# Attention loop of a fused audio-tower layer on one core: both samples' scores in a row, pixel products and outputs half a pair later

## The chip, the cores and the metric

One Trainium2 chip, one of its cores. The metric is the device time of one execution in microseconds (us). TensorE (PE) multiplies matrices into PSUM, VectorE (DVE) and ScalarE (ACT) work elementwise on PSUM and SBUF, GpSimd (POOL) on SBUF, and SyncE (SP) issues transfers. Each engine runs its own instructions strictly in the order in which they are written, and waits on semaphores for the others.

## What is computed

64 samples of 196 tokens with 96 channels go through an attention block that shrinks each sample to 49 tokens, then a retention block and a mixture of experts. Only the first block is touched by the change:

```python
# _L0_tok_ref, B=64, N=196, N_=49, H=12, KD=32, D=64
kv = linear_bn(x, kv_w, ...).reshape(B, N, H, KD + D)
k, v = kv[..., :KD], kv[..., KD:]
q = linear_bn(xs, q_w, ...).reshape(B, N_, H, KD)          # xs: every 2nd row and column of x
attn = einsum('bqhd,bkhd->bhqk', q, k) * scale + bias
attn = softmax(attn, axis=-1)
out = einsum('bhqk,bkhd->bqhd', attn, v).reshape(B, N_, DH)
return linear_bn(hard_swish(out), proj_w, ...)
# h + retention(layernorm(h)), then h + experts(layernorm(h)) follow
```

## The kernel before

The weights are folded so that neither keys nor values are formed for every token. Samples go in pairs, 32 of them: pair i holds sample 2i, called even (b = 0), and 2i+1, called odd (b = 1). Per pair or sample the steps are these, with the function that writes each:

- queries (`q_product`, TensorE, L1080) for both samples, copied to q_t by `copy_q` (ScalarE, L471);
- key side (`g_product`, L1091): the queries times the key weights, into the three banks of s_bank, copied to g_t by `copy_g` (VectorE, L752, two banks) and `copy_g_mid` (ScalarE, L476);
- scores (`s_product`, L1105), five chunks of up to 128 rows (head and query) by 196 tokens, into s_bank;
- `add_bias` (VectorE, L733, also called the take): one chunk each, adds the bias, finds the row's extreme, and so frees the bank; `exps` (ScalarE, L464) takes the exponential and the row's sum; `row_sums` (VectorE, L760) the reciprocal; `normalise_probs` (GpSimd, L380) multiplies;
- `turn_probs` (VectorE, L746), three transpositions per sample, t = 0 to 2, into p_t;
- pixel product (`px_product`, L1120), 28 small matrix products with x_b that add over the tokens in banks 3 to 6, copied to px_t by `copy_px` (ScalarE, L482);
- outputs (`o_product`, L1135), the value weights times px_t, into bank 7 (o_bank), then `relu` (ScalarE, L490) and `hard_swish` (VectorE, L769) into a_t;
- projection (`project`, L1127) of a pair, also into o_bank, and `take_h` (VectorE, L764) into h_all.

The trace shows every float32 product as two TensorE instructions. Several buffers serve more than one step: s_bank is used by queries, key side and scores alike, and banks 3 to 6 by both samples' pixel products.

The order of all this is written by hand, engine by engine, in a function `body` for each of TensorE, VectorE and ScalarE. TensorE's and VectorE's loops hold two bodies per turn, ScalarE's one. TensorE's body of pair i runs: odd scores of pair i; outputs of the odd sample of the pair before; queries of pair i+1; even pixel product; key side of i+1; projection of i-1; even scores of i+1; even outputs; odd pixel product. GpSimd normalises in the order of samples. SP loads the inputs of pair i once the scores (x_t) and the pixel products (x_b) of pair i-2 are done. After the body of pair 30 VectorE makes the first layer-norm moments and inverse roots (L875 to L841) of the next stage, then the last body.

## Time and profile before

| | us |
|---|---|
| median of three runs | 817.86 (816.3 to 820.21) |
| profiled execution | 818.68 |
| its span, first to last instruction | 816.9 |
| of it TensorE busy / its weight loads | 673.8 / 585.5 |
| VectorE / ScalarE / GpSimd busy | 444.7 / 363.2 / 264.2 |

The page gives the busy time of each engine and, in 40 slices, its busy tenths and TensorE's granted clock. The attention loop lies between about 45 and 493 us, the retention block after it to about 600, the experts to the end. A timeline row is start, duration, engine, line, operation and tiles, the count of merged instructions and, in brackets, the idle time before it and what ended it. Since TensorE's instructions overlap, the time that one group costs is read from its start to the start of the next.

### The profile page before, as it was taken

What the parts mean: (1) busy time and instruction counts of PE and PEld (TensorE: products, weight loads), DVE (VectorE), ACT (ScalarE), POOL (GpSimd) and SP (SyncE); (2) the same over time, 40 slices, a digit from 0 to 9 for tenths busy, and PEclk for the clock granted to TensorE, in tenths of its full rate; (3) what the DMA queues carried; (4) which work ended last, traced back from release to release, by engine and by line L of the source; (5) the groups of instructions that cost most, each with busy time, mean ns of one, the idle gap of its engine ahead of it and who ended that gap; (6) DMA issues with size and microseconds to landing.
All of it is one profiled execution on the core that took longest, in us unless ns stands there. A gap on an engine that the chain in (4) does not pass through costs nothing.

```text
span 816.9 us, 28306 instructions
## 1 busy us (share of the span) xinstructions
PE 673.8 (82%) x10694; PEld 585.5 (72%) x10694; DVE 444.7 (54%) x1867; ACT 363.2 (44%) x1103; POOL 264.2 (32%) x457
## 2 busy tenths in 40 slices
PE   4989898989899898989898957899957997767671
PEld 4878787878888888888888844666745776656661
DVE  6566666665656565656565742665535788311110
ACT  1264546464646465555555525655413332132230
POOL 2042323232333323232323210213131110677774
PEclk9999999999999999999999979798856999698986
DMA  8821313131323222222222100000002510255531
GB/s 205 179 69 46 88 43 87 43 87 43 80 50 78 52 72 58 70 59 64 66 61 69 36 1 2 2 3 3 2 2 62 160 31 11 72 118 117 142 65 17
DMA packets 38480, 51.38 MB, mean 63 GB/s; under 512 B 12800, under 2 KB 28591, under 8 KB 38429
## 3 DMA queue, kind: packets, MB, share of 16 engines
q1 hardware_dynamic: 33308, 47.24, 23.0%
q0 software_dynamic: 5120, 3.42, 3.0%
q8 instruction: 37, 0.61, 0.3%
q14 instruction: 15, 0.12, 0.0%
HBM read 45.61 MB, written 5.02 MB: 62 GB/s over the span
## 4 chain that ended last, share of the span: by engine, by line
PE 55%; DVE 21%; issue 8%; POOL 6%; DMA 4%; ACT 3%; DVEq 1%; SPq 1%; POOLq 0%; ACTq 0%
PE psum L1120 17%; PE psum L1105 10%; PE psum L1127 6%; DVE probs L733 5%; DVE p_t L746 3%; PE psum L1135 3%; POOL out_dram L436 3%; PE psum L1091 3%; PE psum L1338 2%; DMA idx_b<-in_idx_dram 2%; DVE a_t L769 1%; PE psum L1470 1%; PE psum L1280 1%; POOL tok L428 1%; PE psum L1304 1%
## 5 line engine op out<-in xcount | busy, mean ns | idle before, releaser
L380 POOL TENSOR_SCALAR probs<-probs,p_rec 128x196 f32<-128x196 f32 (+1 forms) x320 | 132.3, 428 | 317.4 <-DVE p_rec L760 317.4
L464 ACT ACTIVATE probs<-probs,neg_max 128x196 f32<-128x196 f32 (+1 forms) x320 | 143.3, 451 | 100.0 <-DVE neg_max L733 100.0
L1120 PE MATMUL psum<-p_t,x_b 32*97 32x160 f32 (+1 forms) x3584 | 140.9, 300 | 48.5 <-DVE p_t L746 48.5
L1120 PEld LDWEIGHTS psum<-p_t,x_b 32*97 32x97 f32 x3584 | 123.9, 161 | 55.2 <-DVE p_t L746 32.0
L733 DVE CUSTOM_DVE_ANT_0 probs<-psum,bias_neg 128x196 f32<-128x196 f32 (+1 forms) x320 | 97.0, 345 | 59.6 <-PE psum L1105 58.9
L1105 PE MATMUL psum<-x_t,g_t 97*128 97x196 f32 (+1 forms) x640 | 122.6, 340 | 0.7 <-DVE g_t L752 0.7
L1105 PEld LDWEIGHTS psum<-x_t,g_t 97*128 97x128 f32 (+1 forms) x640 | 102.9, 185 | 8.3 <-issue 6.1
L746 DVE STREAM_TRANSPOSE p_t<-probs 128x448 f32<-128x448 f32 (+1 forms) x192 | 99.1, 542 | 0.9
L482 ACT COPY px_t<-psum 97x640 f32<-97x640 f32 x64 | 44.3, 692 | 104.9 <-PE psum L1120 104.9
L752 DVE COPY g_t<-psum 97x392 f32<-97x392 f32 x64 | 33.2, 561 | 80.6 <-PE psum L1091 80.6
L1135 PEld LDWEIGHTS psum<-px_t,v_aug 97*64 97x64 f32 x1536 | 50.0, 137 | 18.8 <-issue 18.2
L464 ACT ACTIVATION_READ_ACCUMULATOR probs<-probs,neg_max 128x1 f32 (+1 forms) x320 | 60.9, 190 | 0.0
L1135 PE MATMUL psum<-px_t,v_aug 97*64 97x49 f32 x1536 | 58.0, 225 | 1.3 <-ACT px_t L482 0.9
L436 POOL DMA_INDIRECT out_dram<-y,idx_all x32 | 49.4, 1545 | 21.0 <-DMA out_dram<-y,idx_all 9.4
L1127 PE MATMUL psum<-proj,a_t 128*98 128x128 f32 x384 | 50.2, 281 | 1.1 <-DVE a_t L769 1.1
L1039 DVE TENSOR_TENSOR y<-psum,b 98x128 f32<-98x128 f32 x32 | 7.8, 286 | 76.8 <-PE psum L1470 59.3
L1127 PEld LDWEIGHTS psum<-proj,a_t 128*98 128x98 f32 x384 | 43.4, 166 | 4.5 <-DVE a_t L769 1.2
L428 POOL DMA_INDIRECT tok<-prob_rows,idx_all x32 | 32.8, 1025 | 29.0 <-DVE idx_all L1017 19.6
L1459 PE MATMUL psum<-tok_t,w 128*128 128x196 f32 x128 | 31.8, 403 | 7.8 <-ACT tok_t L640 7.8
L399 POOL TENSOR_SCALAR rows<-h_all,rstd,nmr 98x128 f32<-98x128 f32 x32 | 13.9, 448 | 74.1 <-DVE nmr L841 74.1
L1470 PE MATMUL psum<-w,ehid 128*98 128x128 f32 x256 | 34.8, 295 | 1.3 <-DVE y L1039 0.7
L1470 PEld LDWEIGHTS psum<-w,ehid 128*98 128x98 f32 x256 | 34.3, 186 | 1.9 <-issue 0.9
(207 smaller groups left out, 1016.3 us busy)
## 6 DMA issues: line engine op xcount, KB each, us to landing
x_b<-in_x_b_dram SPq DMA_DIRECT2D x128, 169.8 KB, 3.3
w<-in_w_dram SPq DMA_DIRECT2D x32, 256.0 KB
x_t<-in_x_t_dram SPq DMA_DIRECT2D x32, 147.0 KB, 2.7
idx_b<-in_idx_dram SPq DMA_DIRECT2D x7, 525.2 KB
prob_rows<-rows SPq DMA_DIRECT2D x1, 1764.0 KB
out_dram<-out_g SPq DMA_DIRECT2D x8, 196.0 KB
x_s<-in_x_s_dram SPq DMA_DIRECT2D x32, 36.8 KB, 3.1
b<-in_b_dram SPq DMA_DIRECT2D x16, 49.0 KB
```

The source lines that it names most:

```text
L380: ins = nc.gpsimd.tensor_scalar(probs[0:m, kp, c, 0:N], probs[0:m, kp, c, 0:N], p_rec[0:m, kp, c:c + 1], 0.0, ALU.mult, ALU.add)
L428: nc.gpsimd.indirect_dma_start(out=tok[e % RING][s][:], out_offset=None, in_=prob_rows, in_offset=bass.IndirectOffsetOnAxis(ap=idx_all[:, ...
L436: nc.gpsimd.indirect_dma_start(out=out, out_offset=bass.IndirectOffsetOnAxis(ap=idx_all[:, e // EG, s, e % EG:e % EG + 1], axis=0), in_=y[ ...
L464: nc.scalar.activation(probs[0:m, kp, c, 0:N], probs[0:m, kp, c, 0:N], ACT.Exp, bias=neg_max[0:m, kp, c:c + 1], scale=-1.0, accum_out=p_su ...
L482: nc.scalar.copy(px_t[:, b, :].rearrange("p (c r x) -> p c r x", c=CH, r=RB), psum[0:CA, 3:3 + RB, 0:CH * SQ].rearrange("p r (c x) -> p c ...
L733: ins = nc.vector.tensor_tensor_reduce(out=probs[0:m, kp, c, 0:N], in0=s_bank[c // 2][0:m, (c % 2) * N:(c % 2 + 1) * N], in1=bias_neg[0:m, ...
L746: nc.vector.transpose(p_t[b][0:m, 2 * t:n, :].rearrange("p c k -> p (c k)"), probs[0:m, b, 2 * t:n, :].rearrange("p c k -> p (c k)")).then ...
L1105: ins = nc.tensor.matmul(s_bank[c // 2][0:m, (c % 2) * N:(c % 2 + 1) * N], g_t[:, b, c * CR:c * CR + m], x_t[p][:, b * N:(b + 1) * N], sta ...
L1120: ins = nc.tensor.matmul(px_bank[r][0:CA, 0:n * SQ], x_b[p][SQ * r:SQ * (r + 1), b, j, :], p_t[b][SQ * r:SQ * (r + 1), 0:n, j * SQ:(j + 1) ...
L1127: ins = nc.tensor.matmul(o_bank[0:T2, 0:D], a_t[p][:, c, :], proj[:, c, :], start=(c == 0), stop=(c == DH // 128 - 1))
L1135: ins = nc.tensor.matmul(o_bank[lo:lo + VD, (h // 2) * NQ:(h // 2 + 1) * NQ], v_aug[:, h, :], px_t[:, b, h * NQ:(h + 1) * NQ], start=True, ...
L1470: ins = nc.tensor.matmul(bank[3][0:TH, s * D:(s + 1) * D], ehid[p % 2][:, c, s * TH:(s + 1) * TH], w2[p][:, c, :], start=(c == 0), stop=(c ...
```

## The change

Each engine's `body` is written in another order, and the calls before and after the loops follow. TensorE's body of pair j now runs: even pixel product of pair j-1; even scores of j; projection of j-2; four of the five odd score chunks of j; even outputs of j-1; odd pixel product of j-1; queries of j+1; fifth odd score chunk; odd outputs of j-1; key side of j+1. The first body has only scores, queries and key side, the second no projection, and behind the last body the products and outputs of pair 31 are written out. VectorE and ScalarE follow the same order. `q_product` loses an argument that was not used.

```diff
@@ -489,24 +489,24 @@
             act.wait_ge(a_ready, k)
         nc.scalar.activation(o_u[:], o_bank[:, 0:6 * NQ], ACT.Relu, bias=three[:, 0:1]).then_inc(u_ready, 1)
 
-    def body(i, first=False, last=False):
-        exps(2 * i + 1, 1, range(0, 2))
+    def body(j, first=False, second=False, last=False):
         if not first:
-            relu(2 * i - 1)
-        exps(2 * i + 1, 1, range(2, 3))
+            copy_px(2 * j - 2, 0)
+            exps(2 * j, 0)
+        exps(2 * j + 1, 1, range(0, 1))
+        if not first:
+            relu(2 * j - 2, second)
+        exps(2 * j + 1, 1, range(1, 2))
+        if not first:
+            copy_px(2 * j - 1, 1)
         if not last:
-            copy_q(i + 1)
-        exps(2 * i + 1, 1, range(3, CH))
-        copy_px(2 * i, 0)
+            copy_q(j + 1)
+        exps(2 * j + 1, 1, range(2, 4))
         if not last:
-            copy_g_mid(i + 1)
-            exps(2 * i + 2, 0, range(0, 1))
-        relu(2 * i, first)
-        if not last:
-            exps(2 * i + 2, 0, range(1, 2))
-        copy_px(2 * i + 1, 1)
-        if not last:
-            exps(2 * i + 2, 0, range(2, CH))
+            copy_g_mid(j + 1)
+        if not first:
+            relu(2 * j - 1)
+        exps(2 * j + 1, 1, range(4, CH))
@@ -523,10 +523,13 @@
         nc.scalar.copy(proj[:, 3 * a:3 * a + 3, :], m_bank[a][:, 0:384].rearrange("p (c e) -> p c e", c=3)).then_inc(weights_copied, 1)
     exps(0, 0)
     body(0, first=True)
-    with act.Fori(1, NP - 1) as i:
-        body(i)
+    body(1, second=True)
+    with act.Fori(2, NP - 1) as j:
+        body(j)
     body(NP - 1, last=True)
-    relu(2 * NP - 1)
+    for b in range(2):
+        copy_px(2 * NP - 2 + b, b)
+        relu(2 * NP - 2 + b)
@@ -770,32 +773,35 @@
                                        in1=o_bank[:, 0:6 * NQ].rearrange("p (c q) -> p c q", c=6),
                                        op0=ALU.min, op1=ALU.mult).then_inc(a_ready, 1)
 
-    def body(i, p, first=False, last=False):
-        add_bias(2 * i + 1, 1, first=first, chunks=range(0, 2))
-        row_sums(2 * i, 0, 1)
-        turn_probs(2 * i, 0, 0, first=first)
-        add_bias(2 * i + 1, 1, chunks=range(2, 4))
-        row_sums(2 * i, 0, 2)
-        turn_probs(2 * i, 0, 1)
-        add_bias(2 * i + 1, 1, chunks=range(4, 5))
+    def body(j, p, first=False, last=False):
+        add_bias(2 * j + 1, 1, first=first, chunks=range(0, 1))
+        row_sums(2 * j, 0, 1)
+        add_bias(2 * j + 1, 1, chunks=range(1, 3))
+        row_sums(2 * j, 0, 2)
+        turn_probs(2 * j, 0, 0, first=first)
+        add_bias(2 * j + 1, 1, chunks=range(3, 4))
+        turn_probs(2 * j, 0, 1)
+        row_sums(2 * j + 1, 1, 0)
         if not first:
-            hard_swish(2 * i - 1, 1 - p, 1)
-        row_sums(2 * i + 1, 1, 0)
-        turn_probs(2 * i, 0, 2)
-        row_sums(2 * i + 1, 1, 1)
-        row_sums(2 * i + 1, 1, 2)
+            hard_swish(2 * j - 2, 1 - p, 0)
+        add_bias(2 * j + 1, 1, chunks=range(4, CH))
+        turn_probs(2 * j, 0, 2)
+        turn_probs(2 * j + 1, 1, 0, first=first)
         if not last:
-            copy_g(i + 1, 0)
-            copy_g(i + 1, 2)
+            copy_g(j + 1, 0)
+            copy_g(j + 1, 2)
         if not first:
-            take_h(i - 1)
-        for t in range(3):
-            turn_probs(2 * i + 1, 1, t, first=first)
+            hard_swish(2 * j - 1, 1 - p, 1)
+        row_sums(2 * j + 1, 1, 1)
         if not last:
-            add_bias(2 * i + 2, 0)
-        hard_swish(2 * i, p, 0)
+            add_bias(2 * j + 2, 0)
+        row_sums(2 * j + 1, 1, 2)
+        turn_probs(2 * j + 1, 1, 1)
         if not last:
-            row_sums(2 * i + 2, 0, 0)
+            row_sums(2 * j + 2, 0, 0)
+        if not first:
+            take_h(j - 1)
+        turn_probs(2 * j + 1, 1, 2)
 
     norms = [0]
 
@@ -880,7 +886,8 @@
         moments(i + 2, mean_var1)
         root(i)
     body(NP - 1, 1, last=True)
-    hard_swish(2 * NP - 1, 1, 1)
+    for b in range(2):
+        hard_swish(2 * NP - 2 + b, 1, b)
@@ -1136,24 +1143,26 @@
                                    start=True, stop=True)
         ins.then_inc(o_ready, 1)
 
-    def body(i, p, first=False, last=False):
-        s_product(2 * i + 1, 1, p)
+    def body(j, p, first=False, second=False, last=False):
         if not first:
-            pe.wait_ge(a_ready, 2 * i - 1)
-            o_product(2 * i - 1, 1)
+            px_product(2 * j - 2, 0, 1 - p, j - 1, first=second)
+            s_product(2 * j, 0, p, j)
+        if not first and not second:
+            project(j - 2, p)
+        s_product(2 * j + 1, 1, p, chunks=range(0, 4))
+        if not first:
+            if not second:
+                pe.wait_ge(h_copied, j - 1)
+            o_product(2 * j - 2, 0)
+            px_product(2 * j - 1, 1, 1 - p, j - 1)
         if not last:
-            q_product(i + 1, 1 - p)
-        px_product(2 * i, 0, p, i, first=first)
+            q_product(j + 1, 1 - p)
+        s_product(2 * j + 1, 1, p, chunks=range(4, CH))
+        if not first:
+            pe.wait_ge(a_ready, 2 * j - 1)
+            o_product(2 * j - 1, 1)
         if not last:
-            g_product(i + 1)
-        if not first:
-            project(i - 1, 1 - p)
-        if not last:
-            s_product(2 * i + 2, 0, 1 - p, i + 1)
-        if not first:
-            pe.wait_ge(h_copied, i)
-        o_product(2 * i, 0)
-        px_product(2 * i + 1, 1, p, i)
+            g_product(j + 1)
@@ -1200,12 +1209,17 @@
     s_product(0, 0, 0, 0, chunks=range(4, CH))
     pe.wait_ge(weights_copied, 6)
     body(0, 0, first=True)
-    body(1, 1)
+    body(1, 1, second=True)
     with pe.Fori(1, NP // 2 - 1) as j:
         body(2 * j, 0)
         body(2 * j + 1, 1)
     body(NP - 2, 0)
     body(NP - 1, 1, last=True)
+    px_product(2 * NP - 2, 0, 1, NP - 1)
+    project(NP - 2, 0)
+    pe.wait_ge(h_copied, NP - 1)
+    o_product(2 * NP - 2, 0)
+    px_product(2 * NP - 1, 1, 1, NP - 1)
     pe.wait_ge(a_ready, 2 * NP - 1)
     o_product(2 * NP - 1, 1)
     project(NP - 1, 1)
```

On TensorE inside the loop, before: the end of the odd scores (L1105), outputs (L1135), queries (L1080), then the even pixel product (L1120). ISA and REGISTER_ALU rows are waits and their register arithmetic.

```order
L1104 REGISTER_ALU
L1105 MATMUL psum<-x_t,g_t 76x196
L1142 REGISTER_ALU
L1135 MATMUL psum<-px_t,v_aug 64x49 x12
L1073 ISA
L1077 ISA
L1080 MATMUL psum<-x_s,wq_t 96x98 x4
L1112 ISA
L1114 ISA
L1120 MATMUL psum<-p_t,x_b 97x160 x3
```

After, on TensorE at the same place: L1127 is now the line of the pixel product, L1087 queries, L1112 scores, L1142 outputs, L1098 key side. The rows stand right behind the odd pixel product, and the last is the start of the next even one.

```order
L1080 ISA
L1084 ISA
L1087 MATMUL psum<-x_s,wq_t 96x98 x4
L1111 REGISTER_ALU
L1112 MATMUL psum<-x_t,g_t 76x196
L1142 MATMUL psum<-px_t,v_aug 64x49 x12
L1092 REGISTER_ALU
L1094 REGISTER_ALU
L1098 MATMUL psum<-q_t,k_aug 97x98 x12
L1119 ISA
L1121 ISA
L1127 MATMUL psum<-p_t,x_b 97x160 x3
```

Between queries and even pixel product there was nothing; now the fifth score chunk, the odd outputs and the key side stand there.

On VectorE inside the loop, before: from the reciprocal of the even sample's last chunk (L760) over the turns (L746) of the even sample and the take of the last odd chunk (L733) to the even sample's last turn, 96x224.

```order
L760 RECIPROCAL p_rec<-p_sum 76x1
L741 REGISTER_ALU
L746 STREAM_TRANSPOSE p_t<-probs 128x448
L731 REGISTER_ALU
L733 ISA probs,neg_max<-psum,bias_neg 76x196
L733 ISA neg_max 76x1
L769 SCALAR_TENSOR_TENSOR a_t<-o_u,psum 128x6x49
L759 ISA
L760 RECIPROCAL p_rec<-p_sum 128x2
L741 REGISTER_ALU
L746 STREAM_TRANSPOSE p_t<-probs 96x224
```

After, on VectorE at the same place, from the even sample's second turn on: L749 turn, L763 reciprocal, L772 hard-swish, L736 take, L755 copy of g_t.

```order
L749 STREAM_TRANSPOSE p_t<-probs 128x448
L762 ISA
L763 RECIPROCAL p_rec<-p_sum 128x2
L772 SCALAR_TENSOR_TENSOR a_t<-o_u,psum 128x6x49
L734 REGISTER_ALU
L736 ISA probs,neg_max<-psum,bias_neg 76x196
L736 ISA neg_max 76x1
L744 REGISTER_ALU
L749 STREAM_TRANSPOSE p_t<-probs 96x224
L749 STREAM_TRANSPOSE p_t<-probs 128x448
L754 REGISTER_ALU
L755 COPY g_t<-psum 97x4x2x49 x2
```

The last even turn still stands behind the take of the last odd chunk, and behind it the first odd turn now comes ahead of the copies of g_t.

## Rows read from the trace of the kernel before

**Rows 1.** The page, parts 1 and 2: TensorE's share, and its granted clock.

```profile
PE 673.8 (82%) x10694; PEld 585.5 (72%) x10694; DVE 444.7 (54%) x1867; ACT 363.2 (44%) x1103; POOL 264.2 (32%) x457
...
PEclk9999999999999999999999979798856999698986
```

**Rows 2.** TensorE's waits, 86 to 445 us: us in total, times, longest.

```profile
PE psum L1120 <- DVE p_t L746: 34.0, 26, 1.4
```

**Rows 3.** Timeline, TensorE, one pair: start, duration, instruction [idle before].

```profile
302.78 1.93 PE L1105 MATMUL psum<-x_t,g_t 97*128 97x196 f32 x10
304.64 0.91 PE L1135 MATMUL psum<-px_t,v_aug 97*64 97x49 f32 x24
305.47 0.92 PE L1080 MATMUL psum<-x_s,wq_t 97*96 97x98 f32 x8
307.61 2.15 PE L1120 MATMUL psum<-p_t,x_b 32*97 32x160 f32 x56 [1.22 <-DVE p_t L746]
309.59 0.86 PE L1091 MATMUL psum<-q_t,k_aug 32*97 32x98 f32 x24
310.38 1.55 PE L1127 MATMUL psum<-proj,a_t 128*98 128x128 f32 x12
311.77 1.82 PE L1105 MATMUL psum<-x_t,g_t 97*128 97x196 f32 x10
313.52 0.91 PE L1135 MATMUL psum<-px_t,v_aug 97*64 97x49 f32 x24
314.36 2.15 PE L1120 MATMUL psum<-p_t,x_b 32*97 32x160 f32 x56
316.44 1.93 PE L1105 MATMUL psum<-x_t,g_t 97*128 97x196 f32 x10
```

**Rows 4.** The same timeline, rows of VectorE and ScalarE.

```profile
303.90 0.36 DVE L733 CUSTOM_DVE_ANT_0 probs<-psum,bias_neg 128x196 f32<-128x196 f32 x1 [1.91 <-PE psum L1105]
...
306.47 0.31 DVE L733 CUSTOM_DVE_ANT_0 probs<-psum,bias_neg 76x196 f32<-76x196 f32 x1
...
306.56 0.47 ACT L471 COPY q_t<-psum 96x392 f32<-96x392 f32 x1
...
306.73 0.07 DVE L733 DVE_READ_ACCUMULATOR2_ANT neg_max<- 76x1 f32 x1
...
307.18 0.38 DVE L746 STREAM_TRANSPOSE p_t<-probs 96x224 f32<-96x224 f32 x1
...
310.50 1.04 DVE L752 COPY g_t<-psum 97x392 f32<-97x392 f32 x2 [2.39 <-PE psum L1091]
...
316.58 0.69 ACT L482 COPY px_t<-psum 97x640 f32<-97x640 f32 x1 [1.16 <-PE psum L1120]
```

**Rows 5.** Windows: PE, PEld, DVE, ACT, POOL busy (x), clock, DMA share, GB/s.

```profile
86.00:99.84 13.84, 12.44 (x224) 11.31 (x225) 8.56 (x38) 7.72 (x28) 4.33 (x11) 1.00 0.27 67
...
182.30:196.00 13.70, 13.68 (x221) 12.71 (x222) 6.77 (x31) 5.76 (x21) 3.38 (x9) 0.88 0.14 36
```

**Rows 6.** Timeline, the loop's start and its end.

```profile
45.51 2.15 PE L1120 MATMUL psum<-p_t,x_b 32*97 32x160 f32 x56 [1.17 <-DVE p_t L746]
...
458.62 2.15 PE L1120 MATMUL psum<-p_t,x_b 32*97 32x160 f32 x56 [1.10 <-DVE p_t L746]
...
466.58 0.09 DVE L875 MEMSET var<- 98x40 f32 x1
...
474.77 0.36 DVE L733 CUSTOM_DVE_ANT_0 probs<-psum,bias_neg 128x196 f32<-128x196 f32 x1
...
478.27 4.06 PE L1120 MATMUL psum<-p_t,x_b 32*97 32x160 f32 x56 [8.06 <-DVE p_t L746]
...
488.30 0.69 ACT L482 COPY px_t<-psum 97x640 f32<-97x640 f32 x1 [2.13 <-PE psum L1120]
...
489.13 0.91 PE L1135 MATMUL psum<-px_t,v_aug 97*64 97x49 f32 x24 [0.91 <-ACT px_t L482]
```

**Rows 7.** Line L380, 100 to 440 us: duration ns min/median/max.

```profile
L380 POOL TENSOR_SCALAR probs<-probs,p_rec x245: 425/428/434, 99.9 to 439.7; 128x196 f32<-128x196 f32 x99, 76x196 f32<-76x196 f32 x24
```

More of the change, by code:

```diff
@@ L1069, in loaded, with q_product @@
                     return 16 * n * (i // 2 + 1) if isinstance(i, int) else 8 * n * (i - p) + 16 * n
-                def q_product(i, p, first=False, second=False):
+                def q_product(i, p, first=False):
                     pe.wait_ge(xt_in[p], loaded(i, p, 2))
```

## The prediction, made before the run

> **What bounds the kernel now.** I read the page's shares first, then who waited for whom inside the attention loop, then the timeline of one pair, then the windows. On the page TensorE is the busiest engine by far, 82% of the span, and its granted clock is at 9 tenths or more in the first 23 of 40 slices, so in the loop it runs at its upper level, 2.4 GHz [rows 1]. The loop over 32 pairs takes more than half of the span: the pixel product of sample 0 starts at 45.51 us, that of sample 60 at 458.62 us [rows 6]. These are 30 pairs in 413.11 us, 13.77 us each.
>
> Inside it TensorE waits at one place only: before the pixel product, for the last turned probabilities, 26 times in 26 pairs, 34.0 us, 1.31 us each [rows 2]. Rows 3 lay out one pair on TensorE. Reading start to start: scores of the odd sample 1.86 us (302.78 to 304.64), outputs 0.83, queries 0.92 (by its own length, since the wait stands behind it), wait 1.22, pixel product of the even sample 1.98, key side (L1091) 0.79, projection 1.39, scores of the next even sample 1.75, outputs 0.84, pixel product of the odd sample 2.08. That is 13.66 us, 12.44 of work and 1.22 of wait; the window of another pair gives the same 12.44 [rows 5]. So the loop is bound by TensorE's work plus one stall, and the stall comes from VectorE's chain: it can begin to take the odd scores only at 303.90, 1.12 us after they start, and its last turn of the even sample starts at 307.18, ends at 307.56, and the product starts at 307.61 [rows 3, 4]. Taking five score chunks and making three turns is done while TensorE has only outputs and queries (1.75 us) to put beside it.
>
> **The change part by part.** No arithmetic instruction is added or removed; all the work of a pair stays, as do the DMAs. What moves is where each piece stands on TensorE, VectorE and ScalarE. GpSimd's and SP's programs stay as they are, but SP's x_b load waits for a pixel product that now comes half a pair later.
>
> Step 1, TensorE's work per pair. In the new order, from the start of pixel product 2j-2: that product 2.08 (a full-height product follows it, as after the odd one today), even scores 1.75, projection 1.39, four of five odd score chunks 4 x 0.37 = 1.49 (1.86 / 5 = 0.37), outputs 0.83, pixel product 2.08, queries 0.92, last chunk 0.37, outputs 0.83, key side 0.79 [rows 3]. Their starts are 0, 2.08, 3.83, 5.22, 6.71, 7.54, 9.62, 10.54, 10.91, 11.74, and the pair ends at **12.53 us**. Bounds: 12.34 if the two new joints cost nothing and the queries' 0.92 shrinks to their pitch once work follows, which is 0.1 below today's 12.44; 12.7 if each of the split scores' two joints costs the 0.1 that separates 2.08 from 1.98. I take 12.53, by the rows of today's joints.
>
> Step 2, whether anything waits if TensorE runs like that. Each wait is checked against the timetable.
> - The key side needs VectorE's take of the last odd chunk. That chunk starts at 10.54. Today the first take starts 1.12 after the scores, with two chunks done; with one chunk that is 0.75, so 11.29. The take and its accumulator read last from 306.47 to 306.80, 0.33 [rows 4], and a hand-over to TensorE costs 0.05. Ready at 11.67, needed at 11.74: **0.07 to spare**, the tightest place.
> - The key side needs also the copy of the queries: today it starts 1.09 after them (305.47 to 306.56) and takes 0.47, and ScalarE's hand-over to TensorE is 0.14 (copy 488.30 for 0.69, product 489.13) [rows 3, 4, 6]. 9.62 + 1.70 = 11.32 against 11.74: 0.42 to spare.
> - The second outputs need the copy of the pixel product: today it starts 2.22 after it (314.36 to 316.58), 0.69 long, plus 0.14. 7.54 + 3.05 = 10.59 against 10.91: 0.32 to spare.
> - The next even pixel product needs the last turn of its sample, behind the last take on VectorE: 11.29 + 0.26 + 0.38 + 0.05 = 11.98 against 12.53 [rows 4], 0.5 to spare. This is the stall of today; it has gone because the product stands behind the outputs and the key side instead of right behind the queries.
> - The odd pixel product at 7.54 needs the last turn of sample 2j-1. VectorE begins to take the even scores at 2.08 + 1.12 = 3.20 and has its five chunks, 0.28 each, by about 4.8, since the last chunk is written at 3.8; then comes a turn twice as wide as the 0.38 one, to 5.5, the take of h behind the projection that ends at 5.22, and the last turn: an estimate of 6.2 from rows 3 and 4, so 1.3 to spare.
> - The even scores need g_t. The copies start 0.91 after the key side and take 1.04 (309.59, 310.50) [rows 3, 4]: 11.74 + 1.95 = 13.69, which is 1.16 into the next pair, against 2.08: 0.9 to spare.
>
> The other engines have room: in 13.84 us VectorE is busy 8.56, ScalarE 7.72, GpSimd 4.33 [rows 5], all far below 12.53. What is queued behind VectorE's new wait for the last chunk (from about 9.3 to 11.3) are the last even turn, the first odd turn, the g copies and a hard-swish; all are counted above or needed only in the next pair. For SP, the x_b load of a pair is released at 9.62 of one body and used at 0 of the body after next, 15.4 us later (2 x 12.53 - 9.62), about as long ahead as today: released at the end of one body, used in the body after next, after its queries.
>
> Step 3, the loop. From pixel product 0 to pixel product 60 it was 413.11. After: the first pair has no projection, 12.53 - 1.39 = 11.14, and 29 pairs at 12.53 are 363.4, together 374.5. Gain **38.6 us**. In this 413.11 lies one pair at a lowered clock: the window from 182.30 has 0.88 granted, which is a stretch at the lower level, 1.2 GHz, and TensorE busy 13.68 instead of 12.44 [rows 5], so about 1.3 us of the gain rests on that not happening again.
>
> Step 4, the ends. At the start TensorE puts the first key side (0.79) ahead of pixel product 0, where it now waits 1.17 [rows 6]; the new order's own waits there (the first takes are late in both) leave it between 0.4 sooner and 1.0 later. I take 0.3 later. At the end VectorE has a block of layer-norm work between its last two bodies, from 466.58 to 474.77, and TensorE idles 8.06 us behind it and resumes at 478.27 [rows 6]. That block stays and the idle stays. But VectorE reaches it 7.96 us after pixel product 60 starts (458.62) today, and in the new timetable right after the last odd turn, at about 6.2: 1.8 sooner. Behind the block both orders have the same chain of turn, product, copy, outputs, swish and projection left; one more output product (0.83) sits there in the new order and fewer scores: 0, with 1 us either way. Ends together: gain 1.5.
>
> Sum: 38.6 + 1.5 = 40.1 us. The profiled execution took 818.68 us (span 816.9 and 1.8 around it): 818.7 - 40.1 = 778.6. The median of the three runs is 817.86, 0.8 below; the profiled one's lowered pair is of that size, so I leave 778.6 as it is.
>
> TensorE's clock is 2.4 GHz in the loop with stalls of 1.2 to 1.4 us, and went down once, at 182.3, and after the idle of 8.06 us [rows 2, 5, 6]. The Trainium skill ("TensorE: Matmul & The Clock Gate", HAM oscillation) says that idle gaps make the gate fall back and that matmul kernels pay for the return each time. By that rule fewer gaps could only help, and by at most the one dip. The trace agrees as to the long idle (the product at 478.27 takes 4.06 us instead of 2.15).
>
> **The rivals.**
> (A) Forecast: every stall in the loop goes, 12.34 to 12.7 per pair: (12.34 - 12.53) x 30 = -6 and +5, so 772 to 784.
> (B) The stall is replaced by a smaller one at the key side. It has 0.07 to spare; each 0.1 us more in TensorE to VectorE to TensorE costs 0.1 x 30 = 3 us. For it: the single-chunk hand-over doesn't occur in the trace. Against it: the 1.12 is measured with a queue wait included. At 0.2 to 0.7 us of stall: 784 to 799.
> (C) The stall moves whole: some ring that I have not seen closes at 13.6 to 13.9 as today's does, within 0.5% of now: 814 to 822. For it: three in-order queues were reordered at once. Against it: the busiest of the others has 4 us of room.
> (D) Slower. The pixel products run at the lower clock now that TensorE never pauses. The product at 182.3 shows the price: that pair's work rose by 1.24. If both products of a pair fell, 2 x 1.24 = 2.5 more, the pair is 15.0, and 30 x (15.0 - 13.77) = 37 us more, 856. It decides from one product per pair. Against it: 12.44 of 13.84 us busy and a clock of 1.00 in the pairs around it [rows 5].
> (E) Slower too: GpSimd is stretched by VectorE, which now works beside it more. Its ten normalisations last 425 to 434 ns with a median of 428, whether VectorE turns at the time or waits [rows 7], 4.3 us a pair. They would bound the pair at 13.77 only if each took 3.2 times as long. At 3.5 times, 15.0 us a pair: about 855. The Trainium skill ("GPSIMD Engine Reference", Specifications) says that GpSimd shares its SBUF interfaces with VectorE and contends with some of its instructions; the spread of 9 ns speaks against it here.
>
> **How the numbers follow.** A 0.77, B 0.12, C 0.04, D 0.04, E 0.01, others between 799 and 814, 0.02. A measurement of this kernel tells about 0.5% (4 us) from no change. Faster: A, B and the others, 0.91. Same: C, 0.04. Slower: D and E, 0.05. The range has A whole and the nearer half of B: 772 to 791.
>
> **What would show it.** The waits of TensorE for the turned probabilities (34.0 us in 26 pairs) gone from the loop, and pixel product 0 to 60 in about 375 us. TensorE busy 12.4 to 12.6 of 12.5. VectorE's wait for scores at the last odd chunk about 2 us. The 8 us idle near the end still there, about 7. A wait at the key side for the takes would be B; a clock below 1.00 in many windows, D; normalisations over 0.5 us, E.

## The result, and the profile after

The changed kernel takes **770.64 us** (median of 4 runs, 766.91 to 773.01) beside 817.11 us for the kernel before in the same series: a ratio of 0.940, 95% interval 0.936 to 0.944. Faster, as forecast, but by 46.5 us and not by 39 to 40. The time is 1.4 us below the low end of the range, so the prediction missed. The profiled execution took 770.14 us (span 768.3), the one before 818.68: 48.5 us between the two.

The page of after, TensorE's share and granted clock, which answer to [rows 1]:

```profile
PE 669.8 (87%) x10694; PEld 584.8 (76%) x10694; DVE 442.9 (58%) x1867; ACT 372.6 (49%) x1103; POOL 264.8 (34%) x457
...
PEclk9999999999999999999999797978658997798886
```

TensorE has nearly the same busy time (669.8 against 673.8 us) in a shorter span, and its share rises from 82% to 87%. The granted clock is as high in the first 22 slices as before. The dip at 182.3 us of the kernel before [rows 5] isn't there.

The list of TensorE's waits between 60 and 420 us, which answers to [rows 2], is empty: not one stall is left in the loop. One pair on TensorE, timeline with start, duration and instruction [idle before]; it answers to [rows 3]:

```profile
285.33 2.15 PE L1127 MATMUL psum<-p_t,x_b 32*97 32x160 f32 x56
287.42 0.92 PE L1087 MATMUL psum<-x_s,wq_t 97*96 97x98 f32 x8
288.17 0.49 PE L1112 MATMUL psum<-x_t,g_t 97*76 97x196 f32 x2
288.60 0.91 PE L1142 MATMUL psum<-px_t,v_aug 97*64 97x49 f32 x24
289.43 0.85 PE L1098 MATMUL psum<-q_t,k_aug 32*97 32x98 f32 x21
290.05 0.35 PE L1127 MATMUL psum<-p_t,x_b 32*97 32x128 f32 x1
290.12 0.26 PE L1098 MATMUL psum<-q_t,k_aug 32*97 32x98 f32 x3
290.20 2.07 PE L1127 MATMUL psum<-p_t,x_b 32*97 32x160 f32 x55
292.20 1.93 PE L1112 MATMUL psum<-x_t,g_t 97*128 97x196 f32 x10
293.96 1.48 PE L1134 MATMUL psum<-proj,a_t 128*98 128x128 f32 x12
295.28 1.49 PE L1112 MATMUL psum<-x_t,g_t 97*128 97x196 f32 x8
296.70 0.91 PE L1142 MATMUL psum<-px_t,v_aug 97*64 97x49 f32 x24
297.54 2.15 PE L1127 MATMUL psum<-p_t,x_b 32*97 32x160 f32 x56
```

From the odd pixel product (285.33) to the next one (297.54) are 12.21 us. No row has an idle time behind it. (The record at 290.05 stands ahead of the last three products of the key side, so TensorE's records are there not quite in the order in which the kernel has them.) The window of that pair, against the first of [rows 5] (PE, PEld, DVE, ACT, POOL busy, clock, DMA share, GB/s):

```profile
285.33:297.54 12.21, 12.21 (x229) 11.16 (x225) 8.38 (x39) 7.89 (x26) 4.16 (x11) 1.00 0.31 72
```

TensorE is busy 12.21 of 12.21 us, where it was 12.44 of 13.84. So two things changed: the wait of 1.22 to 1.4 us went, and the work itself shrank by 0.2 us a pair, with the same instructions. The second was not in the prediction; its "12.53 us" is above both figures. Pairs alternate between 12.20 and 12.31, and over the loop the mean is 12.25. The longer ones hold the branch of TensorE's two-pair loop, behind which the first pixel product doesn't slip in among the last key-side products (as it does at 290.05 above).

What VectorE and ScalarE do in that stretch, beside [rows 4]:

```profile
287.56 0.69 ACT L482 COPY px_t<-psum 97x640 f32<-97x640 f32 x1 [1.09 <-PE psum L1127]
...
288.37 0.48 ACT L471 COPY q_t<-psum 96x392 f32<-96x392 f32 x1
...
288.86 0.36 DVE L736 CUSTOM_DVE_ANT_0 probs<-psum,bias_neg 76x196 f32<-76x196 f32 x1 [1.74 <-PE psum L1112]
...
289.14 0.93 DVE L749 STREAM_TRANSPOSE p_t<-probs 96x224 f32<-96x224 f32 x2
```

VectorE now waits 1.74 us for the last odd chunk, which it takes 0.69 after that chunk's start, and TensorE's key side starts at 289.43, right behind. VectorE's longest wait in total, 60 to 420 us (us in total, times, longest):

```profile
DVE probs L736 <- PE psum L1112: 91.2, 58, 1.8
```

Before, TensorE waited 34.0 us for VectorE in 26 pairs [rows 2]; now it waits for nothing. VectorE waited for TensorE in both orders: some 101 us in these 360 us after, or 3.5 a pair, and some 130 us before, or 5.0 a pair. So VectorE had idle time enough in the old order too; what held TensorE was where in the pair VectorE's turns stood, as the first experiment shows. The loop's start, its end and the end block, which answer to [rows 6]:

```profile
46.28 2.11 PE L1127 MATMUL psum<-p_t,x_b 32*97 32x160 f32 x55
...
412.63 2.07 PE L1127 MATMUL psum<-p_t,x_b 32*97 32x160 f32 x55
...
418.60 0.09 DVE L881 MEMSET var<- 98x40 f32 x1
...
429.66 1.52 PE L1142 MATMUL psum<-px_t,v_aug 97*64 97x49 f32 x24 [7.07 <-DVE a_t L772]
431.12 4.06 PE L1127 MATMUL psum<-p_t,x_b 32*97 32x160 f32 x56
...
444.84 0.29 DVE L767 TENSOR_TENSOR h_all<-psum,proj_shift 98x128 f32<-98x128 f32 x1 [1.47 <-PE psum L1134]
```

Where the 48.5 us are, by the two profiled executions: up to pixel product 0 the new kernel is 0.77 later (46.28 against 45.51). From pixel product 0 to 60 it takes 366.35 instead of 413.11, a gain of **46.8**. From there to the start of the last take of h it takes 32.21 instead of 34.10, a gain of 1.9. Behind that it takes 0.7 less. -0.8 + 46.8 + 1.9 + 0.7 is 48.6, the difference but for rounding. The miss of about 8 us is all in the loop.

### The profile page after: what moved, and what is told of

Same layout as the page of the kernel before. It is cut to its first block, busy times and chain, and to the rows that moved or that the text cites. A ratio compares the mean times of both kernels' runs of the same rounds, so it can differ in the third digit from the quotient of the medians.

```text
span 768.3 us, 28350 instructions
## 1 busy us (share of the span) xinstructions
PE 669.8 (87%) x10694; PEld 584.8 (76%) x10694; DVE 442.9 (58%) x1867; ACT 372.6 (49%) x1103; POOL 264.8 (34%) x457
## 4 chain that ended last, share of the span: by engine, by line
PE 69%; DVE 11%; POOL 6%; issue 5%; DMA 3%; ACT 3%; SPq 1%; POOLq 0%; DVEq 0%; ACTq 0%
PE psum L1127 17%; PE psum L1112 15%; PE psum L1142 7%; PE psum L1134 5%; PE psum L1098 4%; PE psum L1087 3%; POOL out_dram L436 3%; PE psum L1352 2%; POOL tok L428 2%; PE psum L1484 2%; DMA idx_b<-in_idx_dram 2%; PE psum L1294 2%; PE psum L1318 1%; PE psum L1473 1%; PE psum L1241 1%
## 5 line engine op out<-in xcount | busy, mean ns | idle before, releaser
L380 POOL TENSOR_SCALAR probs<-probs,p_rec 128x196 f32<-128x196 f32 (+1 forms) x320 | 132.9, 428 | 270.8 <-DVE p_rec L763 270.8
L736 DVE CUSTOM_DVE_ANT_0 probs<-psum,bias_neg 128x196 f32<-128x196 f32 (+1 forms) x320 | 103.4, 353 | 107.9 <-PE psum L1112 94.4
L1127 PE MATMUL psum<-p_t,x_b 32*97 32x160 f32 (+1 forms) x3584 | 141.0, 297 | 0.0
L1112 PE MATMUL psum<-x_t,g_t 97*128 97x196 f32 (+1 forms) x640 | 128.0, 341 | 0.0
L1127 PEld LDWEIGHTS psum<-p_t,x_b 32*97 32x97 f32 x3584 | 124.1, 161 | 1.9
L1112 PEld LDWEIGHTS psum<-x_t,g_t 97*128 97x128 f32 (+1 forms) x640 | 101.7, 185 | 7.3 <-issue 6.3
L749 DVE STREAM_TRANSPOSE p_t<-probs 128x448 f32<-128x448 f32 (+1 forms) x192 | 102.9, 547 | 1.7 <-POOL probs L380 1.5
L1142 PEld LDWEIGHTS psum<-px_t,v_aug 97*64 97x64 f32 x1536 | 50.6, 139 | 24.5 <-issue 16.5
L1142 PE MATMUL psum<-px_t,v_aug 97*64 97x49 f32 x1536 | 58.6, 226 | 8.4 <-DVE a_t L772 7.1
L1134 PE MATMUL psum<-proj,a_t 128*98 128x128 f32 x384 | 47.7, 274 | 1.1 <-DVE a_t L772 1.1
L1134 PEld LDWEIGHTS psum<-proj,a_t 128*98 128x98 f32 x384 | 45.7, 166 | 2.2 <-DVE a_t L772 1.2
L755 DVE COPY g_t<-psum 97x392 f32<-97x392 f32 x64 | 33.2, 561 | 12.9 <-PE psum L1098 12.9
L1484 PE MATMUL psum<-w,ehid 128*98 128x128 f32 x256 | 38.0, 313 | 1.3 <-DVE y L1046 0.7
L1484 PEld LDWEIGHTS psum<-w,ehid 128*98 128x98 f32 x256 | 37.6, 202 | 1.9 <-issue 0.9
L490 ACT ACTIVATE o_u<-psum,three 128x294 f32<-128x294 f32 x64 | 32.5, 508 | 12.7 <-PE psum L1142 12.7
```

Of the source, the lines that this page charges most:

```text
L380: ins = nc.gpsimd.tensor_scalar(probs[0:m, kp, c, 0:N], probs[0:m, kp, c, 0:N], p_rec[0:m, kp, c:c + 1], 0.0, ALU.mult, ALU.add)
L736: ins = nc.vector.tensor_tensor_reduce(out=probs[0:m, kp, c, 0:N], in0=s_bank[c // 2][0:m, (c % 2) * N:(c % 2 + 1) * N], in1=bias_neg[0:m, ...
L749: nc.vector.transpose(p_t[b][0:m, 2 * t:n, :].rearrange("p c k -> p (c k)"), probs[0:m, b, 2 * t:n, :].rearrange("p c k -> p (c k)")).then ...
L1112: ins = nc.tensor.matmul(s_bank[c // 2][0:m, (c % 2) * N:(c % 2 + 1) * N], g_t[:, b, c * CR:c * CR + m], x_t[p][:, b * N:(b + 1) * N], sta ...
L1127: ins = nc.tensor.matmul(px_bank[r][0:CA, 0:n * SQ], x_b[p][SQ * r:SQ * (r + 1), b, j, :], p_t[b][SQ * r:SQ * (r + 1), 0:n, j * SQ:(j + 1) ...
L1134: ins = nc.tensor.matmul(o_bank[0:T2, 0:D], a_t[p][:, c, :], proj[:, c, :], start=(c == 0), stop=(c == DH // 128 - 1))
```

## The experiments

Two theories of the miss were set against each other. **W**: the work of a pair was over-counted out of [rows 3], above all in the queries' 0.92, which stand there in front of a wait, so that their length holds a pipeline end that following work covers. Then any order without waits gets near 12.27 us a pair. **N**: the new neighbours are what shortens the groups, and the old order without its stall would need its 12.44. Beside them stood the question what the stall hung on, and what bounds the new kernel.

**The old order, VectorE's body reordered alone.** TensorE's and ScalarE's programs are those of before; the first even turn goes ahead of the odd takes, the reciprocal of the last even chunk ahead of the third take, and the last even turn ahead of the fifth take, of the hard-swish and of the odd row sums.

```diff
+                    turn_probs(2 * i, 0, 0, first=first)
...
-                    turn_probs(2 * i, 0, 0, first=first)
+                    row_sums(2 * i, 0, 2)
...
-                    row_sums(2 * i, 0, 2)
...
+                    turn_probs(2 * i, 0, 2)
...
+                    row_sums(2 * i + 1, 1, 0)
...
-                    row_sums(2 * i + 1, 1, 0)
-                    turn_probs(2 * i, 0, 2)
```

> The old kernel with VectorE's order alone changed: the even sample's first turn ahead of the odd takes, its second and third ahead of the fifth take, the hard-swish behind them. No work is left out. Theory W: the old stall is VectorE's order and not TensorE's, so most of 1.31 us goes with this small edit. The third turn then waits for exponentials (to 304.95 in the timeline of before), reciprocal, and GpSimd 0.83 + 0.43, so the pixel product could start 0.6 to 0.9 us sooner: 30 x 0.75 = 22 us, 795. Rival T (TensorE's order needed): takes and turns only trade places and the product waits as before, 812 to 817.

Measured: 791.86 us, ratio 0.965 (0.959 to 0.971). TensorE's waits in the loop, 80 to 420 us, and VectorE's:

```profile
PE psum L1120 <- DVE p_t L746: 12.5, 26, 0.6
...
DVE p_t L746 <- POOL probs L380: 33.0, 27, 1.2
```

The stall fell from 1.31 to 0.48 us a pair and the pair from 13.77 to 12.92. So 29 us (820.85 to 791.86) of the some 46 are to be had without TensorE's order being touched. What is left is no longer VectorE's amount of work, as it now waits itself, 1.2 us a pair, for GpSimd's normalisation before it can turn. In the old order the chain take, exponential, normalisation, turn has to fit beside outputs and queries; the new order gives it half a pair. The work here is still 12.92 - 0.48 = 12.44.

**The same with a short normalisation** (it leaves out three quarters of the columns of the normalisation, and one of GpSimd's instructions takes 310 ns instead of 428).

```diff
-ins = nc.gpsimd.tensor_scalar(probs[0:m, kp, c, 0:N], probs[0:m, kp, c, 0:N], ...
+ins = nc.gpsimd.tensor_scalar(probs[0:m, kp, c, 0:N // 4], probs[0:m, kp, c, 0:N // 4], ...
```

> The old order on TensorE and ScalarE, with the stall before the even pixel product taken away: VectorE turns the even sample's probabilities ahead of the odd takes, and GpSimd normalises only the first quarter of each chunk (that part of the computation is left out). Theory W (work): TensorE's work per pair is the same in both orders once nothing waits, because the queries' 0.92 us held 0.17 of pipeline end that shows only in front of a wait: 12.44 - 0.17 = 12.27 us per pair, 817.1 - 30 x (13.77 - 12.27) = 772 us. Rival N (neighbours): the new order's pairs of neighbours are cheaper by themselves, so the old order without the stall stays at 12.44 us per pair, 777 us. In both no wait of the pixel product for the turns in the loop.

Measured: 793.9 us, ratio 0.968 (0.961 to 0.974), a pair of 12.92 and 12.5 us of stall in 26 pairs, all as in the kernel above. It didn't remove the stall and so says nothing on W or N. Both of its forecasts, 772 and 777, missed. VectorE's wait ahead of the first turn is a little shorter, 80 to 420 us:

```profile
DVE p_t L746 <- PE psum L1120: 26.6, 27, 1.0
```

The profile names another releaser here, the odd pixel product, but the kernel has the turn wait for an earlier product, and in one pair of either run the turn starts 0.12 us behind the end of GpSimd's instructions (286.86 + 0.84 and 287.82 in the run before; 287.16 + 0.59 and 287.87 here). The wait is still the normalisation's, 0.25 shorter, and TensorE's stall stays. So the length of the normalisation isn't what sets the stall here: the two last turns come right behind the third and fourth takes, and these behind the reciprocal, which waits for the last exponential.

**The old order, freed further.** All three even turns stand ahead of the third odd take, and the normalisation covers 8 columns (the rest is left out; 270 ns an instruction instead of 428). The lines below are VectorE's part.

```diff
-                    add_bias(2 * i + 1, 1, chunks=range(4, 5))
+                    turn_probs(2 * i, 0, 2)
+                    add_bias(2 * i + 1, 1, chunks=range(2, CH))
+                    row_sums(2 * i + 1, 1, 0)
```

> The old order on TensorE with the stall taken away altogether: VectorE makes all three turns of the even sample ahead of the third odd take, and GpSimd normalises only 8 columns of each chunk (the rest of that step is left out). The two runs before still stalled 0.39 us. Theory W (work): 12.44 - 0.17 (queries' end, bare only in front of a wait) = 12.27 us per pair and 817 - 45 = 772 us, as good as the new order's 770.6. Rival N (neighbours): 12.44 per pair, 777 us: the new order would be cheaper on TensorE by itself.

Measured: 780.88 us, ratio 0.951 (0.945 to 0.958), 12.58 us a pair. TensorE's waits in the loop are small but there:

```profile
PE psum L1119 <- DVE p_t L746: 3.0, 13, 0.2
```

The pairs without a wait in the list are on its edge too: in one of them the turns end at 283.49 and the product starts at 283.55, 0.96 after the queries (282.59), more than their own 0.92. So this order doesn't separate the theories either.

**The old order with no normalisation at all** (GpSimd's normalisation is left out, the turns wait for the exponentials; VectorE's order as in the kernel above).

```diff
-                            ins = nc.gpsimd.tensor_scalar(...)
-                        ins.then_inc(norm_done, 1)
+                        pool.sem_inc(norm_done, 1)
...
-                    dve.wait_ge(norm_done, 3 * k + t + 1)
+                    dve.wait_ge(exp_done, CH * k + min(2 * t + 2, CH))
```

> The old order on TensorE; VectorE makes the even sample's turns ahead of the third odd take, as in the run before, and GpSimd's normalisation is left out whole, so the turns wait for the exponentials alone and are done before the queries end. Now no wait can be left ahead of the pixel product. Theory W (work): the pair goes to 12.44 - 0.17 = 12.27 us, since queries with work right behind them take 0.75 us of TensorE and not 0.92; 771 to 773. Rival N (neighbours): it stays at 12.44 to 12.48 as in the run before, 776 to 779, and the new order is cheaper by its neighbours.

Measured: 772.2 us (771.32 to 776.33), ratio 0.942 (0.935 to 0.949). TensorE has no wait in the loop and a pair takes 12.37 us, (414.38 - 68.02) / 28. Its timeline:

```profile
285.05 2.15 PE L1115 MATMUL psum<-p_t,x_b 32*97 32x160 f32 x56
287.13 1.93 PE L1100 MATMUL psum<-x_t,g_t 97*128 97x196 f32 x10
288.99 0.91 PE L1130 MATMUL psum<-px_t,v_aug 97*64 97x49 f32 x24
289.83 0.92 PE L1075 MATMUL psum<-x_s,wq_t 97*96 97x98 f32 x8
290.68 2.15 PE L1115 MATMUL psum<-p_t,x_b 32*97 32x160 f32 x56
292.66 0.86 PE L1086 MATMUL psum<-q_t,k_aug 32*97 32x98 f32 x24
293.44 1.55 PE L1122 MATMUL psum<-proj,a_t 128*98 128x128 f32 x12
294.83 1.82 PE L1100 MATMUL psum<-x_t,g_t 97*128 97x196 f32 x10
```

This separates the theories, and **both hold in part**. With work behind them the queries cost 0.85, not 0.92: 0.07 is W's share, the pipeline end that lies bare only in front of a wait. The other rows are those of before (1.86, 0.84, 1.98, 0.78, 1.39), so neither the missing normalisation nor VectorE's order changed them, and the pair is 12.37, where W had 12.27 and N 12.44. The 0.12 from there to the 12.25 of after is N's: the order of the groups. The time, 772.2, lies in W's 771 to 773 by luck: some 3.6 of its 46.1 us against the profiled kernel before were gained outside pixel products 0 to 60.

**The new order with the queries computed twice**, to price them where they stand now.

```diff
-                    for c in range(HCH):
+                    for c in [*range(HCH), *range(HCH)]:
```

> The new order with the queries' four products made twice. It prices one set of queries with work on both sides. Theory W: 0.75 us each, so the pair goes from 12.25 to 13.00 and the kernel gains 31 x 0.75 = 23 us in time, 793 to 794. My prediction's term: 0.92 each, 31 x 0.92 = 28.5, 799. If VectorE's take of the last chunk or the copies bound the new order too, less than 0.75 would show, since they have room behind the longer queries.

Measured: 792.89 us, 22.3 more than after (measured in another series), or 0.72 for each of 31 sets. The trace gives nearly the same for one pair:

```profile
286.34 1.60 PE L1087 MATMUL psum<-x_s,wq_t 97*96 97x98 f32 x16
287.78 0.49 PE L1112 MATMUL psum<-x_t,g_t 97*76 97x196 f32 x2
```

Sixteen products hold TensorE for 1.44 us, eight for 0.75: the second set adds 0.69. The duration column says 1.60 and 0.92, so it overstates what a group costs by its end of 0.16 to 0.17. Its second set stands among queries, so it holds neither a joint nor an end; 0.92 would have given 799. The step that took 0.92 is refuted by a run of its own.

**The odd scores in one piece**, all five chunks before the even outputs.

```diff
-                    s_product(2 * j + 1, 1, p, chunks=range(0, 4))
+                    s_product(2 * j + 1, 1, p)
...
-                    s_product(2 * j + 1, 1, p, chunks=range(4, CH))
```

> The new order with the five odd score chunks in one piece ahead of the even outputs, instead of four there and the fifth behind the queries. Theory W: TensorE's work stays (1.42 + 0.43 = 1.85 against 1.86 in one piece), nothing waits as the key side has more time for the last take: within 2 us of the new kernel, 769 to 773. Rival J (joints): each joint between unlike groups costs about 0.1 us; one joint fewer gives 3 us less, 767. Rival K (key side): the key side or the last even turn did bind in part, so taking the last chunk early gives more than 3 us.

Measured: 774.42 us, ratio 0.944 (0.938 to 0.950), 12.40 a pair ((404.40 - 57.25) / 28): 0.15 worse than split. None of the three forecasts held. The time alone would not tell it from after; the period in the trace does, and the timeline shows why:

```profile
285.64 1.82 PE L1112 MATMUL psum<-x_t,g_t 97*128 97x196 f32 x10
287.39 0.91 PE L1142 MATMUL psum<-px_t,v_aug 97*64 97x49 f32 x24
...
288.23 2.15 PE L1127 MATMUL psum<-p_t,x_b 32*97 32x160 f32 x56
...
290.31 0.92 PE L1087 MATMUL psum<-x_s,wq_t 97*96 97x98 f32 x8
290.45 0.69 ACT L482 COPY px_t<-psum 97x640 f32<-97x640 f32 x1 [1.09 <-PE psum L1127]
...
291.29 0.91 PE L1142 MATMUL psum<-px_t,v_aug 97*64 97x49 f32 x24
```

Queries to outputs is 0.98 instead of 0.75. The outputs now come right behind the queries and have to wait for the copy of the pixel product: 290.45 + 0.69 + 0.14 = 291.28. Product to outputs is 3.06 us, the 3.05 of the prediction's third check. Against these 0.23 us the five chunks in one piece cost 1.75 (285.64 to 287.39), 0.10 less than 1.42 and 0.43 apart: rival J's joint is there too, but smaller than the wait. So the split earns its place: the last chunk's 0.43 us stand where TensorE would wait for that copy.

**Is VectorE a bound of the new kernel?** An extra transposition of 96x448, about 0.6 us, in each of VectorE's bodies, the same edit in the new and in the old order.

```diff
+                    nc.vector.transpose(bias_t[0:96].rearrange("p h q -> p (h q)")[:, 0:448], bias_neg[0:96].rearrange(...)[:, 0:448])
```

> The new kernel with one more transposition of 96x448 (about 0.6 us of VectorE, on idle data) in each VectorE body behind the even sample's second turn. Theory W: VectorE no longer sets the pair (it waits 1.74 us a little later for the last odd chunk), so the time stays at 770.6 within 2 us. Rival V (VectorE still sets it): up to 32 x 0.6 = 19 us more, 790.

In the new order: 772.01 us, ratio 0.940 (0.933 to 0.947), and exactly 12.25 us a pair. TensorE still waits for nothing; VectorE's own waits give way (80 to 400 us, where after has 85.1 us in 53 waits):

```profile
DVE probs L736 <- PE psum L1113: 71.0, 53, 1.6
```

The 14.1 us less are 0.54 a pair, nearly the whole of the 0.6 that one extra transposition lasts.

> The old kernel with the same extra transposition at the same place, in VectorE's chain between the odd scores and the even sample's last turn. Theory W: it is on the path, so nearly all of it shows: 32 x 0.55 = 17 to 19 us more than 817. If it shows nothing, the old stall was not VectorE's chain.

In the old order: 849.64 us, ratio 1.034 (1.028 to 1.041), some 30 us more where 17 to 19 were expected. Half of it is the longer chain: a pair of 14.27 us instead of 13.77, 15 us over 30 pairs. The other half is the clock: a pair in which it falls is about 1.7 us longer. Page, timeline and two windows:

```profile
PEclk9969999999999999999999997888875899698896
```

```profile
92.38 2.15 PE L1121 MATMUL psum<-p_t,x_b 32*97 32x160 f32 x56 [1.74 <-DVE p_t L746]
```

```profile
92.38:106.74 14.36, 12.44 (x225) 11.31 (x225) 8.87 (x39) 7.54 (x26) 4.32 (x11) 1.00 0.26 64
107.00:121.00 14.00, 13.85 (x224) 12.70 (x216) 7.18 (x31) 6.18 (x21) 3.44 (x9) 0.88 0.19 48
```

The granted clock fell to its lower level, 1.2 GHz, ten times in the loop (at about 107, 138, 182, 226, 257, 315, 346, 404, 435 and 479 us), against once in the kernel before and never in after. In the second window TensorE was busy 13.85 us where the first has 12.44: the same instructions, slower. So 0.6 us on VectorE cost the old order 1 us a pair and the new order nothing.

**The end block spread over the last bodies.** TensorE's one remaining idle time, 7.07 us, is behind the layer-norm block on VectorE. Here its four pieces stand one by one ahead of the last four bodies.

```diff
+                moments(0, mean_var1)
+                body(NP - 4, 0)
+                root(-2)
+                body(NP - 3, 1)
+                moments(1, mean_var1)
+                body(NP - 2, 0)
+                root(-1)
...
-                for i in range(-2, 0):
-                    moments(i + 2, mean_var1)
-                    root(i)
```

> The new kernel with VectorE's block of layer-norm work (8.2 us in one piece ahead of the last body) cut into four pieces of 1.3, 2.8, 1.3 and 2.8 us ahead of the last four bodies. Nothing is left out. Theory W: each piece finds some room in VectorE's waits (about 3 us per pair), so TensorE's idle of 7.07 us and the lowered clock behind it (the product at 431.12 took 4.06 us instead of 2.15) mostly go: 5 to 8 us less, 763 to 766. Rival P (pieces cost as before): each piece delays the turns that the next pixel product needs and the sum stays, 769 to 771.

Measured: 764.53 us, ratio 0.932 (0.926 to 0.938), as expected. Two small waits are in place of the long one:

```profile
398.61 0.91 PE L1145 MATMUL psum<-px_t,v_aug 97*64 97x49 f32 x24 [0.86 <-DVE a_t L772]
...
424.34 0.91 PE L1145 MATMUL psum<-px_t,v_aug 97*64 97x49 f32 x24 [1.96 <-DVE a_t L772]
425.18 2.15 PE L1130 MATMUL psum<-p_t,x_b 32*97 32x160 f32 x56
```

The product behind them takes 2.15 us, where after has 4.06 behind its 7.07 us of idle: the clock isn't at its lower level there, which is part of the gain.

**The same pieces two pairs earlier**, so that each has a whole pair to be absorbed.

```diff
-                with dve.Fori(1, NP // 2 - 1) as j:
+                with dve.Fori(1, NP // 2 - 3) as j:
...
+                moments(0, mean_var1)
+                body(NP - 6, 0)
+                root(-2)
+                body(NP - 5, 1)
+                moments(1, mean_var1)
+                body(NP - 4, 0)
+                root(-1)
```

> As the spread norms, with the four pieces two bodies earlier (ahead of pairs 26 to 29), so that none stands right ahead of the last bodies. In the run before, one root piece still cost TensorE 0.86 us of idle and the one ahead of the last body 1.96. If a piece in the middle costs what room it lacks: two pieces x 0.86 and no 1.96, 1 to 2 us less than 764.5, 762.5 to 763.5. If all pieces cost the same wherever they stand: no difference, 764.5.

Measured: **762.93 us** (761.69 to 763.08), ratio 0.929 (0.923 to 0.936), the lowest median of all. It doesn't show that the earlier place is better: the run before had 0.926 to 0.938 on another chip, and the intervals overlap. Up to 425 us four waits are left, of 0.87, 0.35, 0.87 and 0.42 us; the first and the last:

```profile
374.64 0.91 PE L1147 MATMUL psum<-px_t,v_aug 97*64 97x49 f32 x24 [0.87 <-DVE a_t L772]
...
424.70 0.91 PE L1147 MATMUL psum<-px_t,v_aug 97*64 97x49 f32 x24 [0.42 <-ACT px_t L482]
```

**The changed kernel once more**, beside the last two.

> The changed kernel once more, on the same chip as the two above, as their measure: 769 to 772.

Measured: 772.74 us (771.81 to 775.65), ratio 0.943 (0.936 to 0.950), 0.7 us above what was expected and 2.1 above the first measurement. On this chip the kernel before took 819.99, so the gain is 47.2 us, and still above the forecast. In its window TensorE is again busy from end to end:

```profile
284.63:296.83 12.20, 12.20 (x229) 11.15 (x225) 8.37 (x39) 7.89 (x26) 4.17 (x11) 1.00 0.29 72
```

So the old order freed of all waits (772.2) comes as near to it as the intervals can tell. Pixel product 0 to 60 takes 370.6 us there (43.81 to 414.38): 42.5 of the 46.8 us that after gains in that stretch. About nine tenths of what the new order brings is the stall's going, and it brings it without leaving out the normalisation.

## Why the prediction missed

**What bounds the kernel** was read rightly. One stall, for the last turned probabilities, held back a TensorE-bound loop; the change removed it whole, and rival A's mechanism ("every stall in the loop goes") is what happened. B, C, D and E didn't (GpSimd's normalisations still last 428 ns). D's fear, that the clock gives way when TensorE never pauses, came out the other way round: the granted clock is 1.00 in the window that is busy 12.21 of 12.21 us.

**Step 1 failed: "the pair ends at 12.53 us".** It measured 12.25, and 0.28 x 30 is 8.4 us, the size of the whole miss: with 12.25 the same sum gives 770.2. How far outside its range the time fell is less certain than that: the same kernel took 770.64 and, in a later series, 772.74, while the pairs of both traces agree. The term by term comparison, start to start (pair at 285.33):

| term | step 1 | measured | what the runs showed |
|---|---|---|---|
| odd pixel product | 2.08 | 2.09 | |
| queries | 0.92 | 0.75 | 0.07 is the end that only a wait lays bare, 0.10 the neighbour (0.85 ahead of a pixel product, 0.75 ahead of a score chunk) |
| last odd chunk | 0.37 | 0.43 | with the other four 1.85, as 1.86 before |
| even outputs | 0.83 | 0.83 | |
| key side | 0.79 | 0.69 to 0.79 | the next pixel product overlaps its end, except behind the loop's branch; 0.69 is what the 2.77 from 289.43 to 292.20 leave if the product takes 2.08 |
| even pixel product | 2.08 | 2.08 | |
| even scores | 1.75 | 1.76 | |
| projection | 1.39 | 1.32 | it follows scores now, where the key side preceded it |
| four odd chunks | 1.49 | 1.42 | |
| outputs | 0.83 | 0.84 | |

The largest term is the queries, 0.17 of the 0.28. The working chose their own duration "since the wait stands behind it". That is how long the row lasts in front of a wait, and the wrong price where work follows. The same text had noted that the value would shrink to the pitch, but put that into the bound alone. The bound failed too: 12.34 was taken as "0.1 below today's 12.44", but the queries' 0.17 alone lead from 12.53 to 12.36, and the projection's and key side's neighbours were not thought of, though 2.08 beside 1.98 for the same pixel product had shown that a neighbour is worth 0.1. Hence the range of A ended at 772.

**Step 2 held in all its checks.** The key side's margin is 0.16 (last take 288.86 + 0.36 and 0.05 of hand-over against 289.43), where 0.07 was foreseen: the take starts 0.69 after its chunk, not 0.75, and the key side 1.26 after it, not 1.20. The queries' copy ends 0.44 ahead with its hand-over (288.37 + 0.48 + 0.14 against 289.43; foreseen 0.42). The copy of the pixel product has 0.21 (287.56 + 0.69 + 0.14 against 288.60; foreseen 0.32), less because the queries are shorter, and the run with unsplit scores shows that this is a real edge. The last even turn has 0.5 and the last odd turn 1.3, both as foreseen, and the copies of g_t 0.7 (foreseen 0.9).

**Step 3** (374.5 us from product 0 to 60) took over the error of step 1: 366.35. The dip of the clock went, as assumed, but it had been read too small. In the chain that ended last of the kernel before (start, duration):

```profile
182.32 3.48 PE psum L1120 x50
...
197.64 2.15 PE psum L1120 x50
```

These two even pixel products are 15.32 us apart, where an undisturbed pair has 13.66. The dip cost 1.7 us and not 1.3: the window from 182.30 to 196.00 ends before the pair does. Rival D's price, worked out from 1.24, was too small for the same reason.

**Step 4** was right at the end and mis-sized at the start. VectorE reaches its block 5.97 us after pixel product 60 (foreseen 6.2), and the end gains 1.9 (foreseen 1.8); the idle behind it is 7.07 ("about 7"). Pixel product 0 starts 0.8 later and not the 0.3 taken, within the bound of 1.0. From the first scores to it the new order takes 9.33 instead of 8.15, 1.2 more; 0.4 comes back since the first scores start that much earlier.

## What to carry to other kernels

Price a group by the distance to the next start, and take it from a place where work stands behind it; the duration of a group in front of a wait holds a pipeline end (0.07 to 0.17 us here) that vanishes with the wait. In a loop that one engine bounds, give each hand-over half a period in the order of issue instead of making the other engines faster: the extra 0.6 us on VectorE cost nothing after and 30 us before. And when a stall is small, look for one-off idle of the same engine: here the 7 us behind the end block was worth some 10 us more (772.74 to 762.93 on one chip) with an edit of a few lines. A cheap trial pays as well: VectorE's order alone had 29 of the some 46 us.

## What the runs showed of the hardware

In these few traces regular short idling goes with a lower clock. With 1.22 to 1.4 us of idle a pair the granted clock fell once in the loop; with 1.74 to 1.92 us it fell ten times and cost about as much as the longer stall itself; with 0.6 us or less, never between pixel products 2 and 60. Whether the clock is at its upper level at pixel product 0 is another matter, and not one of the order: the new kernel's took 2.2 us in one trace and 3.7 in the other. The Trainium skill ("TensorE: Matmul & The Clock Gate", A second HAM failure mode: psum-queue depth-cycling) tells of a kernel in which frequent micro-idles between groups of matmuls make the gate go back and forth. The window of 107 to 121 us, at 0.88, agrees with it.

The order of the groups changes their cost. The pixel product takes 2.08 ahead of a full-height group and 1.98 ahead of the key side; the projection 1.39 behind the key side and 1.32 behind scores; the queries 0.85 ahead of the pixel product and 0.75 ahead of a score chunk. Both the key side and the pixel product use 32 rows, and at 290.05 the records show the first product of one in the middle of the other. It looks as if joints between groups of different height cost 0.07 to 0.10 us, but that isn't shown, and one row speaks against it: the outputs, a full-height group, cost 0.83 ahead of the queries (304.64 to 305.47) and 0.84 ahead of the pixel product (313.52 to 314.36) [rows 3]. What makes a joint dear wasn't tried.
